# Routing steps in other places, every second scatter from ScalarE's copies, half of P's sums with the exponentials, norm 2 written once

## Chip, core and metric

The kernel runs on one core of one Trainium2 chip. The time is device microseconds from the start to the end of the program on that core. In the text PE is TensorE, DVE is VectorE, ACT is ScalarE, POOL is GpSimd and SP is SyncE; each takes its own instructions strictly in the order in which they are written.

## The reference

One transformer layer over 16 images of 114 tokens (36 patches, one class token, 77 text tokens) with 192 channels, in float32:

```
h = concat([patch_embed(x) + pos, txt], axis=1)                  # 16 x 114 x 192
h = h + attn(layernorm(h))      # 12 heads of 16, qkv plus gated low-rank adapters (8 experts of rank 8)
h = h + ffn(layernorm(h))

def ffn(t):                                                      # 1824 tokens
    scores = sqrt(softplus(t @ gate_w))                          # 8 experts
    idx = top_2(scores + gate_bias)
    w = scores[idx] / max(sum(scores[idx]), 1e-6)
    expert(t, W1, W2, W3) = (silu(min(t @ W1, 10)) * clip(t @ W3, -10, 10)) @ W2     # inner size 768
    return expert_shared(t) + sum over the two chosen experts e of w[e] * expert_e(t)
```

## The kernel before

**Attention.** Sixteen steps, one for each image n. A step on PE holds the scores of image n (L483, L493), its values (L502), the turned rows of image n + 1 (L431) and the turned normalised rows x2 of image n - 1 (L439), the adapters' and the gate's product (L448), the router's logits of image n - 1 (L455), the transposes of the softmax P in two halves (L509), the transpose of the adapter's product (L464, it waits for DVE's L1075), P times V (L521), queries and keys of image n + 1 (L471) and the projection (L537, it waits for DVE's L1123). The matmuls of the shared expert, for pairs of images and from step 2 on, stand between them (L562, L566, L575). ACT makes the exponentials of P, six heads at a time (L830), and copies out of PSUM; DVE makes the row sums of P (`sum_p`, L1102, once for each half), the norms, the residual (L1131) and the routing; POOL makes the two small operations of each reciprocal standard deviation (`rstd_of`, L944 and L947), the square root of the router's scores (L953) and the scatters.

**Routing.** The images go in five groups of 4, 4, 3, 3 and 2. Of each group DVE takes softplus as a series (`softplus_a`, `softplus_b`), POOL the square root, DVE the first choice, the second choice with the running counts (`picks`), the shares (`weights`), and, after three small matmuls that rank the tokens (`rank`, L547 to L549), the rows' places (`place_rows`, which ends with `slots`, L1282). Tables at the top (`SOFT_A`, `FIRST_CHOICE` and so on) say in which step which part of which group stands. Each token's row (its weight, its number, its 192 normalised values) is then scattered twice into the buffer `xs`, at the place of its first and of its second expert.

**Scatters.** Until image 10 both scatters read the same SBUF row, whose weight differs: POOL issues the first (L957), waits until it has landed, writes the second weight into the row (L980) and issues the second (L961). This `seconds(n - 1)` stands at the start of POOL's step, ahead of both `rstd_of`. For the last five images ACT copies the rows into `second` after the last step (L854), and the two scatters follow each other without a wait.

**Fill.** Rows of `xs` that the first eleven images left free are written with filler by SP, eight DMAs of 582 KB (L341). SP issues them once `place_rows` of the third group is done and once image 14's residual is (`h2_done`, for which its loop waits first). The scatters of images 11 to 15 wait for their landing (`fill_out`), as they may overwrite filler.

**Routed experts.** After the last scatter has landed SP loads the rows of 36 tiles of 128 tokens, and the three matrices of each tile's expert run on PE (L696, L704, L719); POOL adds the results into the output by indirect DMA.

## Time and profile before

| | |
|---|---|
| time, median of 3 runs | 571.76 us (571.37 to 573.18) |
| time of the profiled execution | 572.19 us |
| its span, first to last instruction | 570.3 us |
| PE busy | 521.0 us, 91% of the span |
| DVE / ACT / POOL busy | 309.1 / 218.1 / 151.2 us |
| attention, to the end of step 15's PE work | to 259.2 us |
| from there to the first matmul of a routed expert | 259.2 to 302.4 us |
| 36 routed tiles | 302.4 to 558 us, about 7.1 us each |

An attention step begins here with PE's first matmul of the scores. A row of the timeline gives start and length in us, engine, line, operation, output and inputs and the count of instructions merged into the row; in brackets stand the idle time of the engine before it and what ended that. In the table of stretches each engine has its busy time and its instructions in the stretch; the granted clock of PE (1.00 is 2.4 GHz, 0.50 is 1.2 GHz), the share of the DMA engines and GB/s stand last. A busy PE is not yet a PE at its peak; where two steps with the same matmuls differ in length, the longer one waited.

### The profile page before, as it was taken

What the parts mean: (1) busy time and instruction counts of PE and PEld (TensorE: products, weight loads), DVE (VectorE), ACT (ScalarE), POOL (GpSimd) and SP (SyncE); (2) the same over time, 40 slices, a digit from 0 to 9 for tenths busy, and PEclk for the clock granted to TensorE, in tenths of its full rate; (3) what the DMA queues carried; (4) which work ended last, traced back from release to release, by engine and by line L of the source; (5) the groups of instructions that cost most, each with busy time, mean ns of one, the idle gap of its engine ahead of it and who ended that gap; (6) DMA issues with size and microseconds to landing.
All of it is one profiled execution on the core that took longest, in us unless ns stands there. A gap on an engine that the chain in (4) does not pass through costs nothing.

```text
span 570.3 us, 11066 instructions
## 1 busy us (share of the span) xinstructions
PE 521.0 (91%) x3370; PEld 385.2 (68%) x3371; DVE 309.1 (54%) x926; ACT 218.1 (38%) x657; POOL 151.2 (27%) x188
## 2 busy tenths in 40 slices
PE   4897999999989999984867999999999999999993
PEld 2776677778758787863654666666666666666662
DVE  2476667879877898883661333333333333333331
ACT  1354545455425545541102333333333333333330
POOL 0011101050236324347730222222222222222222
PEclk9898989999989999996887999999999999999998
DMA  7602333333322100197123333333333333333321
GB/s 257 182 18 76 104 104 104 111 109 108 114 77 72 27 19 5 36 240 158 46 80 86 79 83 84 83 84 82 85 84 83 84 83 83 83 83 83 83 41 15
DMA packets 42295, 50.17 MB, mean 88 GB/s; under 512 B 5473, under 2 KB 33878, under 8 KB 42134
## 3 DMA queue, kind: packets, MB, share of 16 engines
q1 hardware_dynamic: 33404, 42.67, 25.6%
q0 software_dynamic: 7744, 6.40, 8.0%
q10 hardware_dynamic: 1114, 0.68, 0.4%
q8 instruction: 19, 0.31, 0.2%
q14 instruction: 14, 0.11, 0.1%
HBM read 35.85 MB, written 13.77 MB: 87 GB/s over the span
## 4 chain that ended last, share of the span: by engine, by line
PE 70%; DVE 14%; DMA 5%; issue 5%; POOL 3%; ACT 2%; SPq 1%; POOLq 0%; DVEq 0%; ACTq 0%
PE ps L696 17%; PE ps L719 13%; PE ps L704 9%; PE ps L710 4%; PE ps L562 4%; PE ps L566 3%; PE ps L471 2%; PE ps L575 2%; DVE psum_r L1102 2%; PE ps L537 2%; ACT prob L830 2%; PE ps L509 2%; PE ps L502 1%; PE ps L521 1%; DMA xs<-rows,slot 1%
## 5 line engine op out<-in xcount | busy, mean ns | idle before, releaser
L1452 DVE TENSOR_SCALAR ubuf<-ps 128x384 f32<-128x384 f32 x72 | 39.9, 555 | 133.6 <-PE ps L704 133.6
L1026 POOL DMA_INDIRECT acc<-yout,idx x36 | 56.5, 1568 | 200.2 <-DVE meta L1464 102.1
L696 PE MATMUL ps<-w,xT 128*128 x288 | 106.7, 494 | 0.9 <-ACT xT L917 0.9
L719 PEld LDWEIGHTS ps<-wdn,hTs 128*128 128x128 f32 x432 | 69.2, 190 | 20.0 <-issue 20.0
L719 PE MATMUL ps<-wdn,hTs 128*128 x432 | 79.8, 335 | 0.7 <-ACT hTs L911 0.7
L911 ACT COPY hTs<-ps 128x384 f32<-128x384 f32 x72 | 34.3, 478 | 110.4 <-PE ps L710 110.4
L696 PEld LDWEIGHTS ps<-w,xT 128*128 128x128 f32 x288 | 50.1, 194 | 21.6 <-issue 3.1
L704 PE MATMUL ps<-wtail,xT 64*128 64x384 f32 x288 | 56.2, 508 | 0.0
L944 POOL TENSOR_TENSOR st<-st,cst 114x1 f32<-114x1 f32 x32 | 8.1, 253 | 163.7 <-DVE st L1136 92.3
L830 ACT ACTIVATE prob<-ps,smx 114x114 f32<-114x114 f32 x192 | 50.4, 408 | 0.1
L562 PE MATMUL ps<-x2p,wsh 128*128 128x228 f32 x192 | 49.9, 386 | 0.0
L907 ACT ACTIVATE gbuf<-ps 128x384 f32<-128x384 f32 x72 | 35.3, 490 | 12.1 <-PE ps L704 7.2
L562 PEld LDWEIGHTS ps<-x2p,wsh 128*128 128x128 f32 x192 | 36.0, 204 | 1.7 <-issue 1.1
L704 PEld LDWEIGHTS ps<-wtail,xT 64*128 64x128 f32 x288 | 24.8, 186 | 16.7 <-issue 7.5
L566 PE MATMUL ps<-x2p,wst 64*128 64x228 f32 x192 | 33.9, 432 | 0.0
L1470 DVE TENSOR_SCALAR yout<-ps,meta 128x192 f32<-128x192 f32 x36 | 15.0, 418 | 29.4 <-PE ps L719 29.4
L836 ACT COPY probT<-ps 114x684 f32<-114x684 f32 x32 | 25.1, 785 | 12.2 <-PE ps L509 12.1
L915 ACT COPY xT<-ps 128x128 f32<-128x128 f32 x36 | 9.5, 265 | 52.7 <-PE ps L690 52.7
L1020 POOL CAST idx<-meta 128x1 uint32 (+1 forms) x36 | 27.7, 768 | 7.6 <-DVE meta L1464 7.6
L1097 DVE TENSOR_REDUCE smx<-ps 114x6 f32<-114x684 f32 x32 | 26.3, 865 | 5.2 <-PE ps L493 5.2
L845 ACT ACTIVATE gbuf<-ps 128x456 f32<-128x456 f32 x24 | 13.6, 568 | 39.6 <-PE ps L566 39.6
L509 PE MATMUL ps<-cst,prob 114*114 114x114 f32 x192 | 25.6, 270 | 2.2 <-ACT prob L830 2.2
(167 smaller groups left out, 866.5 us busy)
## 6 DMA issues: line engine op xcount, KB each, us to landing
wtail<-in_w SPq DMA_DIRECT2D x72, 192.0 KB, 3.1
w<-in_w SPq DMA_DIRECT2D x16, 384.0 KB, 4.1
xs<-filler SPq DMA_DIRECT2D x8, 582.0 KB, 8.2
wdn<-in_w SPq DMA_DIRECT2D x8, 576.0 KB, 6.1
xin<-xs SPq DMA_DIRECT2D x36, 97.0 KB
w<-in_patches SPq DMA_DIRECT2D x1, 1332.0 KB, 11.0
acc<-hsum SPq DMA_DIRECT2D x12, 85.5 KB
h<-in_txt SPq DMA_DIRECT2D x15, 57.8 KB
```

Of the source, the lines that this page charges most:

```text
L509: last = nc.tensor.transpose(bank(a // 3)[0:N, (a % 3) * N:(a % 3 + 1) * N], prob[0:N, a * N:(a + 1) * N], ident[0:N, 0:N])
L562: mm(bank(up_banks(k)[up])[:, to], wsh[:, up * I + at:up * I + at + P], x2p[p % 2][:, 0, :], start=True, stop=False)
L566: last = mm(bank(up_banks(k)[up])[:, to], wst[part, at:at + P], x2p[p % 2][part, 1, :], start=False, stop=True)
L696: mm(ps[:, 2 * up + half, 0:HALF], xT[s][:, 0, :], w13[:, e, at:at + HALF], start=True, stop=False)
L704: mm(ps[:, 2 * up + half, 0:HALF], xT[s][part, 1, :], wtail[s][part, half * HALF:(half + 1) * HALF], start=False, stop=True).then_inc(done, 1)
L719: last = mm(ps[:, 6, 0:D], hT[half][:, k, :], wdn[:, e, kk * D:(kk + 1) * D], start=(kk == 0), stop=(kk == I // P - 1))
L830: last = nc.scalar.activation(prob[0:N, a * N:(a + 1) * N], bank(a // 3)[0:N, (a % 3) * N:(a % 3 + 1) * N], ACT.Exp, bias=smx[n % 2][:, a: ...
L907: nc.scalar.activation(gbuf[half][:, 0:HALF], ps[:, half, 0:HALF], ACT.Silu).then_inc(silu_done, 1)
L911: cp(hT[half][:, :, :].rearrange("p k n -> p (k n)"), ps[:, 4 + half, 0:HALF]).then_inc(rhT_done, 1)
L1020: pool.tensor_copy(idx[s][:, :], meta[:, bass.ds(t, 1), ID]).then_inc(idx_done, 1)
L1026: pool.indirect_dma_start(acc[:, :], bass.IndirectOffsetOnAxis(idx[s][:, 0:1], 0), yout[s][:, :], None, compute_op=ALU.add).then_inc(y_out ...
L1452: V.tensor_scalar(ubuf[half][:, 0:HALF], ps[:, 2 + half, 0:HALF], -LIMIT, LIMIT, ALU.max, ALU.min)\
```

## The change

1. Each part of the routing gets a place (step, and within it EARLY, ahead of the logits' copy; LATE_IN, after the shared expert's sum; END). Softplus is cut into three parts. The first two groups are placed a step sooner (step 7 and 11, was 8 and 12), and POOL's square root stands at the start of a step.
2. ACT copies every image's rows into `second` (16 images, was 5), the second weight goes there, and both scatters of an image are issued one after the other with no wait for a landing. The copies of single weights (L980) are gone. Of the last images, 8 and 9 are scattered at the start of step 15, and 10 after the fourth group's square root; 11 before the last square root, 12 to 15 after it.
3. P's second half is summed by ACT as it takes the exponentials (`accum_out`); DVE sums the first half alone, and the second half's exponentials no longer wait for DVE's sums.
4. Norm 2 is written once, 192 columns (was 192 and then 64 of them again for the doubled half). PE turns 128 and 64 columns; ACT copies the turned rows out in two copies (was one), and a third copy of 64 partitions doubles them (`x2T_again`), for which the shared expert's first matmul of a pair waits.
5. In step 15 the first choice of the fourth group moves in front of the residual, and after it the work for the last group's softplus goes ahead of the shared expert's; the buffers `hbuf1` and `yout` lie in `probT` now.

```diff
+EARLY, LATE_IN, END = range(3)
-SOFT_A = {5: 0, 9: 1, 12: 2, 15: 3}
-SOFT_B = {6: 0, 10: 1, 13: 2, 15: 3}
+SOFT_A = {(4, END): 0, (8, END): 1, (12, EARLY): 2, (14, END): 3}
+SOFT_B = {(5, EARLY): 0, (9, EARLY): 1, (12, LATE_IN): 2, (15, EARLY): 3}
+SOFT_C = {(5, LATE_IN): 0, (9, LATE_IN): 1, (12, END): 2, (15, EARLY): 3}
+ROOT = {6: 0, 10: 1, 13: 2, 15: 3}
-FIRST_CHOICE = {7: 0, 11: 1, 14: 2}
-SECOND_CHOICE = {8: 0, 12: 1, 14: 2}
-SHARES = {8: 0, 13: 1, 14: 2}
-FIRST_SCATTERS = {8: (0,), 9: (1,), 10: (2,), 11: (3,), 13: (4, 5), 14: (6, 7), 15: (8, 9, 10)}
+FIRST_CHOICE = {(6, LATE_IN): 0, (10, LATE_IN): 1, (13, LATE_IN): 2}
+SECOND_CHOICE = {(7, EARLY): 0, (11, EARLY): 1, (14, EARLY): 2}
+PLACE = {7: 0, 11: 1, 14: 2}
+SHARES = {(7, LATE_IN): 0, (11, LATE_IN): 1, (14, LATE_IN): 2}
+SCATTERS = {8: (0, 1), 9: (2, 3), 12: (4, 5), 14: (6, 7), 15: (8, 9)}
...
+                if k % ROUNDS == 0 and c == 0:
+                    pe.wait_ge(x2T_twice, 2 * p + 2)
...
-                cp(x2p[n // 2 % 2][:, :, n % 2 * N:(n % 2 + 1) * N], bank(6)[:, X2T0:X2T0 + N2].rearrange("p (c n) -> p c n", c=2))\
-                    .then_inc(x2T_done, 1)
+                at = slice(n % 2 * N, (n % 2 + 1) * N)
+                cp(x2p[n // 2 % 2][:, 0, at], bank(6)[:, X2T0:X2T0 + N])
+                cp(x2p[n // 2 % 2][0:PP, 1, at], bank(6)[0:PP, X2T0 + N:X2T0 + N2]).then_inc(x2T_done, 1)
+            def x2T_again(n):
...
+                act.wait_ge(x2T_done, n + 1)
+                cp(x2p[n // 2 % 2][PP:P, 1, at], x2p[n // 2 % 2][0:PP, 1, at]).then_inc(x2T_twice, 1)
...
             def p_exp(n, half):
                 act.wait_ge(smax, 2 * n + half + 1)
-                if n >= 1:
-                    act.wait_ge(p_summed, 2 * n - 1 + half)
+                if n >= 1 and half == 0:
+                    act.wait_ge(p_summed, n)
...
-                                                ACT.Exp, bias=smx[n % 2][:, a:a + 1])
+                                                ACT.Exp, bias=smx[n % 2][:, a:a + 1],
+                                                accum_out=psum_r[n % 2][:, 0, a:a + 1] if half else None)
...
-            def seconds(n):
...
-                    pool.wait_ge(scat1, 16 * (out[-1] + 1))
-                for m in out:
-                    pool.tensor_copy(rows[:, m, WT:WT + 1], w2nd[:, m:m + 1]).then_inc(weighted, 1)
...
+            def scatter(n):
...
+                pool.wait_ge(weights, g + 1)
+                pool.wait_ge(slots, g + 1)
+                if n >= B - TAIL:
+                    pool.wait_ge(fill_out, 16 * E)
+                pool.indirect_dma_start(xs[:, :], bass.IndirectOffsetOnAxis(slot[:, 0, n:n + 1], 0),
+                                        rows[:, n, 0:ROW], None).then_inc(scat1, 16)
+                pool.wait_ge(staged, n + 1)
+                pool.indirect_dma_start(xs[:, :], bass.IndirectOffsetOnAxis(slot[:, 1, n:n + 1], 0),
+                                        second[:, n, :], None).then_inc(scat2, 16)
...
             def step(n):
-                seconds(n - 1)
+                for m in SCATTERS.get(n, ()):
+                    scatter(m)
+                if n in ROOT:
+                    square_root(ROOT[n])
+                if n == B - 1:
+                    scatter(10)
                 if n + 2 < B:
                     rstd_of(n + 2, mv1, 8, rstd1)
...
-            seconds(B - 1)
-            pool.wait_ge(fill_out, 16 * E)
-            tail(0)
-            tail(1)
+            scatter(11)
             square_root(len(GROUPS) - 1)
...
-            def sum_p(n, half):
+            def sum_p(n):
...
-                for at, src in ((X0, slice(0, D)), (ROW, slice(P, D))):
-                    last = V.tensor_scalar(rows[:, n, at:at + src.stop - src.start], h2(n)[:, src], st[:, n, 10:11],
-                                           st[:, n, 13:14], ALU.subtract, ALU.mult)
-                last.then_inc(x2_done, 1)
+                V.tensor_scalar(rows[:, n, X0:ROW], h2(n)[:, :], st[:, n, 10:11], st[:, n, 13:14], ALU.subtract, ALU.mult)\
+                    .then_inc(x2_done, 1)
...
+                else:
+                    first_choice(len(GROUPS) - 2)
                 residual(n)
...
-            first_choice(last - 1)
+            choose(last - 1, M2, 1)
             norm2(B - 1)
-            second_choice(last - 1)
+            running_picks(last - 1)
+            shares(last - 1)
             logit_copy(B - 1, last, GROUPS[last][0], logit_ps)
             absolute(last)
             place_rows(last - 1)
-            shares(last - 1)
-            shared_clip(z - 1, 2)
             softplus_a(last)
             softplus_b(last)
+            softplus_c(last)
+            shared_clip(z - 1, 2)
```

POOL around the end of attention, from step 15's first wait to the last square root. `rows<-w2nd` is a copy of second weights, `rt<-rt,cst` a square root (24 columns for the fourth group, 16 for the last), `st<-st,cst` the pair that makes a reciprocal standard deviation, here image 15's of norm 2. Before:

```order
L980 COPY rows<-w2nd 114x1 x2
L961 DMA xs<-rows,slot 17408x194 x2
L957 DMA xs<-rows,slot 17408x194 x3
L953 TENSOR_TENSOR rt<-rt,cst 114x24
L944 TENSOR_TENSOR st<-st,cst 114x1
L947 TENSOR_TENSOR st<-st,cst 114x1
L980 COPY rows<-w2nd 114x1 x3
L961 DMA xs<-rows,slot 17408x194 x3
```

After, from the last scatter of image 9 on:

```order
L980 DMA xs<-second,slot 17408x194
L967 TENSOR_TENSOR rt<-rt,cst 114x24
L977 DMA xs<-rows,slot 17408x194
L980 DMA xs<-second,slot 17408x194
L958 TENSOR_TENSOR st<-st,cst 114x1
L961 TENSOR_TENSOR st<-st,cst 114x1
L977 DMA xs<-rows,slot 17408x194
L980 DMA xs<-second,slot 17408x194
L967 TENSOR_TENSOR rt<-rt,cst 114x16
```

The two weight copies, each behind a landing, are gone. Ahead of the fourth group's root now stand four scatters in a row (images 8 and 9). Between it and image 15's pair stand two scatters, where before none stood; and ahead of the last root stand the two of image 11, where before the second scatters of images 8 to 10 and all four of images 11 and 12 stood.

ACT in step 7, between the copy of image 8's turned rows and the first of P's transposed copies. `x2p<-ps` copies the turned rows of image 6, `gbuf<-ps` is the shared expert's activation, `st<-ps,st` the gate's exponential. Before:

```order
L794 COPY xT_0<-ps 128x228
L798 COPY x2p<-ps 128x2x114
L830 ACTIVATE prob<-ps,smx 114x114 x6
L845 ACTIVATE gbuf<-ps 128x456
L830 ACTIVATE prob<-ps,smx 114x114 x6
L803 ACTIVATE st<-ps,st 114x8
L836 COPY probT<-ps 114x684 x2
```

After:

```order
L796 COPY xT_0<-ps 128x228
L801 COPY x2p<-ps 128x114
L802 COPY x2p<-ps 64x114
L839 ACTIVATE prob<-ps,smx 114x114 x6
L808 COPY x2p<-x2p 64x114
L855 ACTIVATE gbuf<-ps 128x456
L839 ACTIVATE prob,psum_r<-ps,smx 114x114 x6
L812 ACTIVATE st<-ps,st 114x8
L846 COPY probT<-ps 114x684 x2
```

One more copy stands ahead of the first half's exponentials and one ahead of the second half's, and each exponential of the second half has a sum to write.

DVE in step 7, from the maxima of the scores to the copy of the logits and on to the adapter's product `xh<-ps,st`, for which PE's L464 waits. Before:

```order
L1097 TENSOR_REDUCE smx<-ps 114x6 x2
L1160 TENSOR_SCALAR ubuf<-ps 128x456
L1149 COPY lg<-ps 114x8
L1068 TENSOR_REDUCE st<-ps 114x1
L1056 BN_STATS st<-h 114x6
L1059 BN_AGGR st<-st 114x2
L1102 TENSOR_REDUCE psum_r<-prob 114x6
L1154 SCALAR_TENSOR_TENSOR gbuf<-gbuf,ps 128x456
L1073 RECIPROCAL st<-st 114x1
L1075 SCALAR_TENSOR_TENSOR xh<-ps,st 114x64
```

After, to the copy of the logits and the one row behind it; from there to `xh` the rows follow as before:

```order
L1146 TENSOR_SCALAR ubuf<-ps 128x456
L1221 TENSOR_REDUCE rs<-rt 114x4
L1222 TENSOR_TENSOR rt<-rt,rs 114x32
L1223 TENSOR_TENSOR rt<-rt,cst 114x32
L1224 TENSOR_REDUCE rs<-rt 114x4
L1225 TENSOR_TENSOR rt<-cst,rs 114x32
L1242 TENSOR_TENSOR before<-rt 114x32
L1243 TENSOR_TENSOR before<-before 114x32
L1244 TENSOR_TENSOR before<-before 114x32
L1135 COPY lg<-ps 114x8
L1055 TENSOR_REDUCE st<-ps 114x1
```

Eight operations of the second choice stand in front of the logits' copy now (they stood at the same place of step 8).

## Rows read from the trace of the kernel before

**Rows 1.** The page: shares of the span in the chain that ended last.

```profile
PE 70%; DVE 14%; DMA 5%; issue 5%; POOL 3%; ACT 2%; SPq 1%; POOLq 0%; DVEq 0%; ACTq 0%
```

**Rows 2.** Stretches: step 4; steps 7+8, 9+10, 11+12, 13+14; step 15; the tail.

```profile
78.39:92.46 14.07, 14.07 (x126) 11.37 (x124) 10.98 (x29) 7.82 (x26) 1.48 (x5) 1.00 0.32 106
121.52:150.49 28.97, 28.97 (x254) 23.50 (x252) 25.35 (x82) 14.95 (x50) 3.16 (x8) 1.00 0.34 109
150.49:183.05 32.56, 29.99 (x249) 23.51 (x247) 24.79 (x72) 14.82 (x49) 13.50 (x15) 0.95 0.34 108
183.05:212.44 29.39, 29.34 (x254) 23.57 (x252) 25.56 (x84) 14.94 (x50) 8.74 (x15) 1.00 0.10 25
212.44:242.70 30.26, 29.73 (x254) 23.55 (x253) 26.53 (x90) 14.94 (x50) 11.62 (x14) 1.00 0.07 19
242.70:259.18 16.48, 13.87 (x106) 10.49 (x104) 12.09 (x42) 5.87 (x18) 8.10 (x10) 0.90 0.97 240
259.18:302.44 43.26, 25.88 (x117) 19.68 (x117) 23.04 (x102) 5.98 (x15) 24.93 (x22) 0.77 0.35 89
```

**Rows 3.** Timeline of step 9, POOL and PE: start, length, instruction, idle before it.

```profile
158.99 0.18 POOL L980 COPY rows<-w2nd 114x1 f32<-114x1 f32 x1 [5.22 <-DMA xs<-rows,slot]
...
165.31 0.91 PE L537 MATMUL ps<-ow_sb,oT 128*114 128x192 f32 x4 [2.57 <-DVE oT L1123]
```

**Rows 4.** Timeline of step 7, DVE, ACT and PE around P's second half.

```profile
126.44 0.17 DVE L1149 COPY lg<-ps 114x8 f32<-114x8 f32 x1 [0.23 <-PE ps L455]
...
126.58 1.65 ACT L830 ACTIVATE prob<-ps,smx 114x114 f32<-114x114 f32 x6
...
128.16 0.32 ACT L803 ACTIVATION_READ_ACCUMULATOR st<-ps,st 114x1 f32 x1
128.25 0.85 ACT L836 COPY probT<-ps 114x684 f32<-114x684 f32 x1
...
128.72 0.28 DVE L1075 SCALAR_TENSOR_TENSOR xh<-ps,st 114x64 f32<-114x64 f32 x1
...
128.96 0.75 PE L509 MATMUL ps<-cst,prob 114*114 114x114 f32 x6
...
129.55 0.26 PE L464 MATMUL ps<-cst,xh 114*128 114x114 f32 x1
```

**Rows 5.** SP's fill, line L341: length, first and last start, time to landing.

```profile
L341 SPq DMA_DIRECT2D xs<-filler x8: 372/380/567, 242.8 to 255.6; - x8
...
DMA to landing us min/median/max: 4.1/8.2/10.8
```

**Rows 6.** Timeline of the tail, all engines, from step 15 to the first row load.

```profile
253.09 0.33 POOL L980 COPY rows<-w2nd 114x1 f32<-114x1 f32 x2 [6.43 <-DMA xs<-rows,slot]
...
266.91 0.61 PE L439 MATMUL ps<-cst,rows 114*128 114x114 f32 x2 [7.73 <-issue]
...
269.47 1.35 ACT L854 COPY second<-rows 114x193 f32<-114x193 f32 x5
...
273.13 1.12 POOL L957 DMA_INDIRECT xs<-rows,slot  x1 [1.39 <-DVE second L1269]
...
278.55 2.95 POOL L953 TENSOR_TENSOR rt<-rt,cst 114x16 f32<-114x16 f32 x1
...
281.53 0.17 DVE L1241 TENSOR_TENSOR rt<-rt,cst 114x16 f32<-114x16 f32 x1 [3.07 <-POOL rt L953]
...
286.48 0.17 DVE L1282 CAST slot<-rs 114x4 uint32<-114x4 f32 x1
...
287.54 1.12 POOL L957 DMA_INDIRECT xs<-rows,slot  x1 [3.23 <-DVE slot L1282]
...
292.08 1.51 POOL L961 DMA_INDIRECT xs<-second,slot  x1 [0.30 <-issue]
...
297.89 1.98 SPq L355 DMA_DIRECT2D xin<-xs  x2
```

**Rows 7.** First scatters, whole run: length in ns, min/median/max, first and last start.

```profile
L957 POOL DMA_INDIRECT xs<-rows,slot x16: 1112/1118/1377, 152.4 to 290.7; - x16
```

More of the change, by code:

```diff
@@ L1007, in _ @@
                 step(n)
-            seconds(B - 1)
-            pool.wait_ge(fill_out, 16 * E)
-            tail(0)
-            tail(1)
+            scatter(11)
             square_root(len(GROUPS) - 1)
-            for k in range(2, TAIL):
-                tail(k)
+            for n in range(12, B):
+                scatter(n)
             def add_rows(t, s):
@@ L1307, in step @@
                     embedded(3)
[L1308 to L1313 removed]
+                routing(n, EARLY)
                 if n >= 1:
@@ L1364, in step @@
                     embedded(4)
-                if n == 14:
-                    shares(SHARES[n])
+                routing(n, END)
             dve.wait_ge(pos_done, 1)
```

144 lines of the change are left out of this document (57 added, 87 removed).

## The prediction

> **What bounds the kernel now.** I read the chain of waits first: PE holds 70% of the span, DVE 14%, DMA, issue and POOL together 13% [rows 1]. So the kernel is PE's work, and a change that removes none of it can only give back time in which PE waits. The table of stretches shows where. Step 4 takes 14.07 us with PE busy throughout: that is a step at PE's own pace. Steps 7+8, 9+10, 11+12 and 13+14 take 28.97, 32.56, 29.39 and 30.26 us [rows 2], so twice 14.07 = 28.14 leaves 0.8, 4.4, 1.2 and 2.1 us, part of which is PE work too (the three rank matmuls, 0.5 us a group). Step 15 and the tail to the first routed tile last 16.48 and 43.26 us, and in the tail PE is busy for 25.88 of the 43.26 [rows 2]. The routed tiles run on as they are; the change touches nothing in them but where two buffers lie. So three places matter: the steps with scatters, the steps into which routing is moved, and the tail.
>
> In step 9 the cause is plain: POOL waits 5.22 us until a first scatter has landed, `rstd_of` stands behind that, DVE's norm 1 behind this, and PE's projection comes 2.57 us late [rows 3]. The tail has the same pattern and more: POOL waits 6.43 us for the landing of images 6 and 7, then issues three scatters and the fourth root before image 15's `rstd_of`; PE sits idle for 7.73 us before it can turn image 15 at 266.91. From there: places of the fourth group, POOL's scatters from 273.13, the last root at 278.55, DVE's choice from 281.53 to the places at 286.65, POOL's last scatters from 287.54 to 292.08, the row load at 297.89 [rows 6].
>
> **The change part by part.**
>
> *Scatters without a wait, steps 9+10.* POOL's step now opens with four scatters, each 1.12 us [rows 7] and 0.30 us apart [rows 6], 5.7 us in all, and no landing. They are issued in the time in which POOL stood idle before norm 1's figures came. The 2.57 us go, and with them what followed (PE's clock is 0.95 over the two steps, it fell to the lower level behind the wait [rows 2]). I take 14.65 + 14.1 = 28.75 against 32.56: **-3.8 us**. If the four scatters were not hidden, the cost would be what they overrun norm 1's figures, under 1 us.
>
> *ACT's share of the sums.* The one accumulator read in the trace starts at 128.16 and the next instruction at 128.25: 0.09 us of ACT's time, though its row is 0.32 long [rows 4]. Six of them delay the second half by 0.56 us. The copy of turned rows in two costs +0.06 (two of half the columns against one; bounds 0 and 0.25), the doubling copy 0.19; the bound above is the five staging copies, (1.35 - 0.35) / 4 = 0.25 each [rows 6]. Together P's second half is ready 0.8 us later. In step 7 its last exponential ends at 126.58 + 1.65 = 128.23 and PE turns it at 128.96: 0.73 us of room, of which a signal needs some 0.05. So an odd step loses about 0.06 ahead of the first half and 0.06 at the second; the gate's exponential is later too, and the adapter's product (ends 129.00, PE wants it at 129.55 [rows 4]) is then about 0.15 late. I take **0.3 us for an odd step**, nothing for an even one, where more PE work stands between the halves. DVE loses one of two sums and one norm write a step; that shortens no step that PE already fills, but it pays for the routing that is moved in behind it. Steps 0 and 1 hold little PE work, there I let the whole delay through: 0.5 + 0.6 = **+1.1**. The 11 more staging copies (0.25 each) stand at ACT's end of a step, where it waits for PE.
>
> *Second choice EARLY in odd steps.* In steps 7 and 11 eight dependent operations (about 0.21 each: 27 of the same kind fill 281.53 to 286.65 [rows 6]) stand ahead of the logits' copy, 1.7 us. DVE waits 0.23 there now, and PE has 0.55 of room at the adapter's product [rows 4]: about 0.9 us of waiting is new, in place of the 0.3. Each of the two steps also takes over 0.5 us of rank matmuls from the step behind it, and loses about 0.2 of waiting at the projection. So 7+8 come to 15.6 + 14.07 = 29.7 (**+0.7**), 11+12 to 15.55 + 14.1 = 29.65 (**+0.25**). Three softplus parts of five operations (EARLY in step 5 and 9) fall under the same room but for 0.1. 13+14 lose the late norms that group 2's old places made: 14.45 + 14.9 = 29.35 (**-0.9**). Steps 2 to 6 I set to nothing (step 3 +0.25, step 5 -0.3).
>
> Attention: -3.8 + 1.1 + 0.7 + 0.25 - 0.9 = **-2.7 us**.
>
> *The tail.* POOL no longer waits at 253.09. From about 244 it issues four scatters (5.7), the fourth root (24 columns; 2.95 x 24 / 16 = 4.4 at most [rows 6]) and two more scatters (2.8): image 15's `rstd_of` is done near 257.5, and PE turns image 15 near 258 instead of at 266.91. By the same 6.2 us as now (266.91 to 273.13) image 11 could be scattered at 264.2. But that scatter waits for the fill. Its last DMA is issued at 255.6 and the longest landing is 10.8 us [rows 5]: 266.4, or 23.7 us behind the start of step 15. SP issues the fill once image 14's residual is done, in both kernels, and the DMA engines are full while it runs (share 0.97 over step 15 [rows 2]), so this end moves with step 15 and not before it. **The fill is what comes last now**, and behind that wait on POOL stand image 11's two scatters and the last square root. From 266.4: 0.9 to the scatter (as from the places' end at 286.65 to 287.54), 2.6 for two scatters, 2.95 for the root, 5.15 for DVE's choice and places: 278.0, against 286.65 [rows 6]. What follows (four scatters, landing, row load, first tile) is the same in both. **-8.7 us.** DVE's other work up to there (fourth group's picks, shares and places, the last softplus, five shared expert operations) is some 11 us and fits between 257.5 and 273. PE has the last pair's matmuls; its waits of 2 us at 256 and of 2 to 4 us for the shared expert's product may leave it at the lower clock, as it is 0.77 over the tail now [rows 2]. Then the last group's rank matmuls, which stand behind that work in PE's queue, come up to 3 us late. I take **+0.7** for that.
>
> Sum: -2.7 - 8.7 + 0.7 = -10.7 on the profiled execution's 572.19 us: 561.5. That run stands 0.4 above the median of 571.76, so I predict **561.0 us**.
>
> **Two rules of the Trainium skill.** First the rows: the first scatters take 1112, 1118 and 1377 ns at least, in the middle and at most [rows 7], though DVE is busy for 54% to over 80% of the stretches around them. The Trainium skill, "SBUF — State Buffer" (the port table and its practical consequences), says that VectorE and GpSimd share a pair of ports, that an instruction of VectorE with two SBUF inputs contends with a GpSimd instruction that reads SBUF, and that the one that comes second is blocked. By that rule the scatters that now stand among softplus operations would be longer; with every one at the 1.38 us maximum the eight on the tail's path cost 2 us more. The rows speak against it, and it is a rival below. Second, PE's idle 7.73 us are followed by a stretch at the lower clock; the Trainium skill, "TensorE: Matmul & The Clock Gate", Part 1, says that the throttled state is the default and that activity lifts it. The trace agrees, and this is the reason behind the 0.7.
>
> **The rivals.**
>
> *A: the accumulator reads don't overlap (slower).* If each costs its row of 0.32 us and not 0.09, P's second half is 2.2 us late instead of 0.8, and all sixteen steps wait: about 1.1 to 1.4 us each, 17 us more, **578 us**. It decides from about 0.22 us a read, where the gain of 10.7 is used up. Against it: in the trace the next instruction starts 0.09 behind the read. For it: that next one is a copy, not another exponential that sums.
>
> *B: the fill doesn't hold the tail.* Were it in by 262, image 11 would go at 264.2 rather than 267.3: 3 us less, **558 us**. Against it: the landing of 10.8 us, and no fewer bytes to move but one scatter.
>
> *C: attention gives nothing and PE's clock costs its 3 us.* The routing operations make new waits in steps 5, 7, 9 and 11 that eat the 2.7: 572.2 - 8.7 + 2.5 to 3 = 566 less 0.4, **565.5 us**. For it: DVE is busy for 25.35 of 28.97 us in steps 7+8 already [rows 2].
>
> *D: scatters lengthen as they are packed* (the first rule above): **563 us**, with the end of the fill unmoved.
>
> *E: it does not do what it says*: POOL's scatters are held by another wait (`staged`, `slots`) and norm 1 is late as now. Then the 3.8 stay: **565 us**. Against it: the places are done a step ahead of their scatters, and the staging copy a step after its image.
>
> **How the numbers follow.** Forecast 0.55, A 0.06, B 0.12, C 0.15, D 0.05, E 0.04, and 0.03 for something not named. The forecast's own spread is 558.5 to 563.5. The range takes in B and C: 556.5 to 566.5. About 0.3% (1.7 us) can be told from no change; faster by more 0.90, within it 0.04, slower 0.06 (A).
>
> **What the profile after would show.** POOL: no idle of 5 or 6 us for a landing, four scatters in a row at the start of steps 8, 9, 12, 14 and 15; a wait for the filler ahead of image 11's scatter, near 23.7 us after step 15's start. PE: 14.1 to 14.7 us in steps 9 and 10; 15.5 us in steps 7 and 11 with a wait for `xh`; the idle 7.73 us gone down to about 2. ACT: accumulator reads about 0.09 us apart from what follows. The tail from the end of step 15's scores to the first tile some 9 us shorter. I am wrong if steps 2 to 15 take more time in sum than before (A or C), or if the last root starts before 24 us behind step 15's start (B).

## The result, and the profile after

The changed kernel takes **563.13 us** (median of 4 runs, 560.99 to 564.13) beside 571.94 us for the kernel before on the same chip: a ratio of 0.984, with a 95% interval from 0.980 to 0.987. It is faster by 8.8 us. The forecast was 561.0 us with a range of 556.5 to 566.5. The profiled execution after took 562.37 us with a span of 560.4 us (before: 572.19 and 570.3).

The chain of waits first, the line that answers to [rows 1], shares of the span by engine:

```profile
PE 77%; DMA 6%; ACT 5%; DVE 3%; SPq 3%; issue 3%; POOL 2%; POOLq 0%; ACTq 0%; DVEq 0%
```

DVE's share has fallen from 14% to 3% and PE's has risen from 70% to 77%. ACT has gone from 2% to 5%: that is new, and the experiments come back to it. Now the stretches, the same ones as in [rows 2] (from, to and length in us, then busy time of PE, weight loads, DVE, ACT and POOL, then granted clock, DMA share, GB/s): step 4, steps 7+8, 9+10, 11+12, 13+14, and all from the start of step 15 to the first routed tile.

```profile
78.66:92.99 14.33, 14.33 (x126) 11.47 (x124) 10.03 (x27) 8.98 (x35) 1.48 (x5) 1.00 0.32 104
...
122.08:151.94 29.86, 29.52 (x255) 23.54 (x253) 22.58 (x73) 17.33 (x68) 8.04 (x13) 1.00 0.38 118
151.94:181.04 29.10, 28.98 (x249) 22.90 (x247) 23.40 (x74) 17.24 (x67) 13.23 (x14) 1.00 0.38 121
181.04:211.04 30.00, 29.50 (x254) 23.53 (x252) 24.53 (x83) 17.32 (x68) 7.85 (x13) 1.00 0.09 25
211.04:240.65 29.61, 29.49 (x255) 23.54 (x253) 23.78 (x83) 17.32 (x68) 11.24 (x11) 1.00 0.07 20
240.65:292.76 52.11, 39.17 (x223) 29.97 (x221) 32.99 (x134) 12.42 (x40) 27.98 (x23) 0.84 0.56 143
```

By stage, in us (the starts of the steps are read from PE's first score matmul):

| stage | before | after | difference |
|---|---|---|---|
| up to step 0 | 21.46 | 21.75 | +0.3 |
| steps 0 to 3 | 56.93 | 56.91 | 0.0 |
| steps 4 to 14 | 164.31 | 161.99 | -2.3 |
| step 15 to the first routed tile | 59.74 | 52.11 | -7.6 |
| routed tiles to the end | 267.8 | 267.7 | -0.1 |

Step 9 on POOL, which answers to [rows 3], shows four scatters one behind the other and norm 1's figures behind them, with no wait for a landing; PE has no wait at its projection in this step:

```profile
153.27 1.17 POOL L977 DMA_INDIRECT xs<-rows,slot  x1 [0.30 <-issue]
154.74 1.12 POOL L980 DMA_INDIRECT xs<-second,slot  x1 [0.30 <-issue]
156.17 1.12 POOL L977 DMA_INDIRECT xs<-rows,slot  x1 [0.30 <-issue]
157.59 1.12 POOL L980 DMA_INDIRECT xs<-second,slot  x1 [0.30 <-issue]
158.73 0.20 POOL L958 TENSOR_TENSOR st<-st,cst 114x1 f32<-114x1 f32 x1
```

The tail on POOL, which answers to [rows 6]:

```profile
247.59 4.20 POOL L967 TENSOR_TENSOR rt<-rt,cst 114x24 f32<-114x24 f32 x1
...
254.99 0.61 POOL L961 TENSOR_TENSOR st<-st,cst 114x1 f32<-114x1 f32 x1
265.73 1.17 POOL L977 DMA_INDIRECT xs<-rows,slot  x1 [10.14 <-DMA xs<-filler]
267.20 1.12 POOL L980 DMA_INDIRECT xs<-second,slot  x1 [0.30 <-issue]
268.34 2.94 POOL L967 TENSOR_TENSOR rt<-rt,cst 114x16 f32<-114x16 f32 x1
...
277.83 1.12 POOL L977 DMA_INDIRECT xs<-rows,slot  x1 [0.85 <-issue]
```

What waits for that root is DVE's choice; on PE, the turn of image 15 and, behind the choice, the last rank matmuls:

```profile
271.32 0.17 DVE L1229 TENSOR_TENSOR rt<-rt,cst 114x16 f32<-114x16 f32 x1 [5.83 <-POOL rt L967]
```

```profile
256.18 0.29 PE L440 MATMUL ps<-cst,rows 114*128 114x114 f32 x1 [1.94 <-issue]
...
274.61 0.34 PE L547 MATMUL ps<-before,cst 114*114 114x16 f32 x2 [0.75 <-DVE before L1244]
```

Image 15 is turned at 256.18 after 1.94 us of idle time, where it was 266.91 after 7.73. POOL then has nothing to do for 10.14 us: it waits for the fill. This is the new bound that the prediction named, and it lets go 25.1 us behind the start of step 15. All that follows (two scatters, root, choice, last places at 276.95, last scatters from 277.83, row load at 288.19 where it was 297.89) hangs on it.

### The profile page after: what moved, and what is told of

It reads as the page before. It is cut to its first block, busy times and chain, and to the rows that moved or that the text cites. A ratio compares the mean times of both kernels' runs of the same rounds, so it can differ in the third digit from the quotient of the medians.

```text
span 560.4 us, 11176 instructions
## 1 busy us (share of the span) xinstructions
PE 519.9 (93%) x3370; PEld 383.8 (68%) x3371; DVE 293.1 (52%) x894; ACT 236.2 (42%) x796; POOL 149.4 (27%) x177
## 4 chain that ended last, share of the span: by engine, by line
PE 77%; DMA 6%; ACT 5%; DVE 3%; SPq 3%; issue 3%; POOL 2%; POOLq 0%; ACTq 0%; DVEq 0%
PE ps L698 17%; PE ps L721 13%; PE ps L706 9%; PE ps L564 5%; PE ps L712 4%; PE ps L471 4%; ACT prob L839 4%; PE ps L568 4%; PE ps L509 2%; PE ps L502 2%; PE ps L577 2%; DMA xs<-filler 2%; PE ps L521 2%; PE ps L537 2%; PE ps L483 2%
## 5 line engine op out<-in xcount | busy, mean ns | idle before, releaser
L1013 POOL DMA_INDIRECT acc<-probT,idx x36 | 56.4, 1568 | 200.2 <-DVE meta L1453 103.9
L925 ACT COPY hTs<-ps 128x384 f32<-128x384 f32 x72 | 34.4, 479 | 110.3 <-PE ps L712 110.3
L839 ACT ACTIVATE prob<-ps,smx 114x114 f32<-114x114 f32 x192 | 57.7, 361 | 0.4
L564 PE MATMUL ps<-x2p,wsh 128*128 128x228 f32 x192 | 47.1, 369 | 0.0
L564 PEld LDWEIGHTS ps<-x2p,wsh 128*128 128x128 f32 x192 | 34.5, 196 | 1.5 <-issue 1.1
L1459 DVE TENSOR_SCALAR probT<-ps,meta 128x192 f32<-128x192 f32 x36 | 15.0, 418 | 31.2 <-PE ps L721 31.2
L471 PE MATMUL ps<-xT,wa_sb 128*128 128x114 f32 x192 | 25.5, 282 | 0.5 <-ACT xT L817 0.5
```

What stands on the lines that cost most here:

```text
L471: last = mm(bank(b)[:, 0:N], wa_sb[:, c, col:col + P], xT1[n % 2][:, c, :], start=(c == 0), stop=(c == 1))
L564: mm(bank(up_banks(k)[up])[:, to], wsh[:, up * I + at:up * I + at + P], x2p[p % 2][:, 0, :], start=True, stop=False)
L839: last = nc.scalar.activation(prob[0:N, a * N:(a + 1) * N], bank(a // 3)[0:N, (a % 3) * N:(a % 3 + 1) * N], ACT.Exp, bias=smx[n % 2][:, a: ...
L925: cp(hT[half][:, :, :].rearrange("p k n -> p (k n)"), ps[:, 4 + half, 0:HALF]).then_inc(rhT_done, 1)
L1013: pool.indirect_dma_start(acc[:, :], bass.IndirectOffsetOnAxis(idx[s][:, 0:1], 0), yout[s][:, :], None, compute_op=ALU.add).then_inc(y_out ...
```

## The experiments

Each kernel was timed beside the kernel before; the medians of before moved between 569.6 and 573.5 us from one group of runs to the next. The first four steps, moreover, take between 56.9 and 60.4 us with the same code (last section), so effects under 2 us are read from the stretches of the profiles and not from the medians. From step 4 on, identical steps agree there within 0.03 us where nothing waits for a landing. Steps 9 and 10 of the kernel before do wait for one and do not agree: 32.56 us in its own profile, 31.08 in that of experiment 3, which has the same scatters and the same routing.

### 1. The scatters put back in the order of before

The first edit: `FIRST_SCATTERS` and the pair `firsts(n)`, `seconds(n)` again, each second behind a wait for its first's landing, but from ScalarE's copies.

```
-                for m in SCATTERS.get(n, ()):
-                    scatter(m)
-                if n in ROOT:
-                    square_root(ROOT[n])
-                if n == B - 1:
-                    scatter(10)
+                seconds(n - 1)
                 if n + 2 < B:
                     rstd_of(n + 2, mv1, 8, rstd1)
+                if n == B - 1:
+                    firsts(n)
+                if n in ROOT:
+                    square_root(ROOT[n])
                 rstd_of(n, mv2, 12, rstd2)
+                if n < B - 1:
+                    firsts(n)
```

> The changed kernel with the scatters back in the order of before (a first scatter at a step's end, its second at the next step's start behind a wait for the first's landing; in the tail images 11 and 12 ahead of the last root); routing in its new places, sums and copies as in the changed kernel. Theory (the landing waits on POOL are what the change took away, in steps 9 and 10 and ahead of image 15's norm): steps 9+10 go from 29.09 to about 32.5 us, TensorE's idle time ahead of image 15's turn from 1.9 to 7 us or more, the first routed tile stands 59 us or more behind the start of step 15 instead of 52.1: 572 to 574 us, no gain left. Rival (the new places of the routing carry half of the gain): 566 to 569 us.

It took 587.7 us (ratio 1.027, 1.016 to 1.037), more than the kernel before. The tail came back as foretold: the first routed tile stands 59.9 us behind step 15. But steps 6 and 10 took 19.2 and 22.3 us, each with a wait of PE for `oT` (3.26 and 5.83 us). That is the edit's own doing: the root stood behind `rstd_of(n + 2)`, and with the new places of the routing, DVE wants this root within the same step. So it says nothing of step 10. In step 9, where no root stands, POOL waited 5.19 us for the landing and the step took 14.97 us, only 0.2 more than in the changed kernel. That spoke against the theory, so it was run again with the root kept at the step's start:

```
+                if n in ROOT:
+                    square_root(ROOT[n])
                 seconds(n - 1)
                 if n + 2 < B:
                     rstd_of(n + 2, mv1, 8, rstd1)
```

> As the last run with the scatters in the order of before, but with the square roots kept where the changed kernel has them, at the start of POOL's step ahead of the waits (there they stood behind the first norm's figures and made steps 6 and 10 late by themselves). Theory (the landing wait on POOL is by itself what cost step 9 its 3.5 us): steps 9 and 10 together about 32.5 us. Rival (a wait of 5.2 us on POOL is covered, and it took VectorE's longer step, with the second half of P's sums and the routing behind norm 1, to make it show): 29.1 to 29.8 us. Both expect the tail as before, the first routed tile 58 to 60 us behind step 15, since there the waits stand ahead of image 15's norm: 570 to 574 us.

572.97 us (ratio 1.002, 0.999 to 1.006): the gain is gone. POOL in step 9 (image 0's second scatter) and in step 10 (the root and image 1's second scatter), then both steps as stretches:

```profile
162.06 1.15 POOL L1000 DMA_INDIRECT xs<-second,slot  x1 [5.68 <-DMA xs<-rows,slot]
...
170.75 5.46 POOL L967 TENSOR_TENSOR rt<-rt,cst 114x32 f32<-114x32 f32 x1
177.16 1.18 POOL L1000 DMA_INDIRECT xs<-second,slot  x1 [0.94 <-DMA xs<-rows,slot]
```

```profile
153.55:168.56 15.01, 14.89 (x125) 11.51 (x123) 12.22 (x41) 8.34 (x33) 4.34 (x7) 1.00 0.34 111
168.56:184.84 16.28, 14.57 (x125) 11.55 (x123) 11.15 (x33) 8.90 (x34) 9.33 (x8) 1.00 0.36 114
```

31.29 us, between the two theories (32.5 and at most 29.8). A landing wait of 5.68 us costs step 9 only 0.24 us; step 10, where the root of 5.46 us hides all of the landing but 0.94, loses 1.96 us, with a wait of PE for `oT` of 1.71. Yet norm 1's figures are about equally late in both, done 10.5 us into step 9 and 10.7 us into step 10. What differs is DVE's work between norm 1 and `oT`. First step 9 of the kernel before, then steps 9 and 10 of this one:

```profile
161.87 0.38 DVE L1063 TENSOR_SCALAR xh<-h,st 114x192 f32<-114x192 f32 x1 [1.93 <-POOL st L947]
...
164.86 0.40 DVE L1123 TENSOR_TENSOR oT<-ps,osum 128x228 f32<-128x228 f32 x1
```

```profile
164.11 0.38 DVE L1073 TENSOR_SCALAR xh<-h,st 114x192 f32<-114x192 f32 x1 [1.00 <-POOL st L961]
...
165.93 0.39 DVE L1134 TENSOR_TENSOR oT<-ps,osum 128x228 f32<-128x228 f32 x1
...
179.26 0.38 DVE L1073 TENSOR_SCALAR xh<-h,st 114x192 f32<-114x192 f32 x1 [2.12 <-POOL st L961]
...
182.21 0.39 DVE L1134 TENSOR_TENSOR oT<-ps,osum 128x228 f32<-128x228 f32 x1
```

From one to the other it is 1.82 us in step 9 of this kernel, where five operations of softplus stand between. It is 2.95 in step 10, where the first choice and two operations of the shared expert do, and 2.99 in step 9 of the kernel before, where nine operations of softplus do. So cutting softplus into three parts was part of step 9's gain.

The order of the scatters is worth 2.2 us in these two steps (31.29 to 29.10). The other 1.3 (32.56 to 31.29) is not shown to belong to the change. The kernel of experiment 3, which is the kernel before but for its logits, took 31.08 us for the same two steps:

```profile
150.01:166.06 16.05, 14.50 (x126) 11.57 (x124) 12.65 (x38) 7.13 (x24) 4.69 (x8) 1.00 0.32 104
166.06:181.09 15.03, 14.51 (x125) 11.60 (x123) 11.77 (x34) 7.69 (x25) 7.90 (x8) 1.00 0.39 124
```

There POOL waited 4.77 us in step 9, PE waited 1.55 at the projection, and the granted clock stayed at 1.00; in the profile before it was 5.22 and 2.57 us, and the clock fell. Between that kernel and this one, both with the old order, step 9 gains 1.0 us (16.05 to 15.01) and step 10, into which the root and the first choice have moved up, loses 1.2 (15.03 to 16.28).

The tail stands at 58.3 us. From step 4 to the first routed tile this kernel takes 222.5 us, the changed one 214.1, the one before 224.05: with the old order of the scatters 8.4 us come back, 6.2 of them in the tail.

### 2. The sums back on DVE

```
-                                                ACT.Exp, bias=smx[n % 2][:, a:a + 1],
-                                                accum_out=psum_r[n % 2][:, 0, a:a + 1] if half else None)
+                                                ACT.Exp, bias=smx[n % 2][:, a:a + 1])
...
                     gated(n + 1)
+                sum_p(n, 1)
                 row_sums(n)
```

> The changed kernel, but VectorE sums both halves of P again, as before, and no exponential sums. Theory (ScalarE's six accumulator reads, 0.09 us apart from what follows, delay the second half, and PE waits for it): odd steps 14.77 -> 14.3 to 14.5 us, step 3 16.29 -> 15.5, even steps 14.33 -> 14.25 at most, in all 2 to 3.5 us less than the changed kernel: about 560 us. Rival (VectorE's relief pays for it: its 0.86 us more a step make PE wait elsewhere, above all in steps 7 and 11 where the second choice was moved in): the steps stay or grow, 563 to 567 us.

561.25 us (ratio 0.984, 0.975 to 0.992). Steps 3, 4, 5 and 7:

```profile
63.63:79.27 15.64, 14.11 (x114) 10.38 (x112) 9.84 (x25) 7.80 (x27) 1.82 (x5) 0.89 0.29 95
79.27:93.47 14.20, 14.20 (x126) 11.47 (x124) 10.81 (x28) 8.48 (x29) 1.48 (x5) 1.00 0.33 105
93.47:108.01 14.54, 14.53 (x126) 11.55 (x124) 12.92 (x42) 7.79 (x27) 1.82 (x5) 1.00 0.33 102
122.43:137.97 15.54, 14.98 (x131) 12.13 (x129) 13.04 (x46) 7.89 (x27) 1.69 (x4) 1.00 0.31 97
```

Step 3 loses 0.65 us and steps 4 and 5 lose 0.13 and 0.23, less than expected; step 7 is unchanged at 15.54, now with more waiting for DVE: the rival holds there. Steps 4 to 14 give back 0.7 us in sum. In this kernel, then, moving half of the sums to ScalarE is no gain: it costs some 1.4 us with step 3. The median cannot show that (the ratio is that of the changed kernel). Why it reaches even steps is seen on ACT in step 4 of the changed kernel (first half, doubling copy, second half with its reads):

```profile
81.91 1.57 ACT L839 ACTIVATE prob<-ps,smx 114x114 f32<-114x114 f32 x6
83.50 0.28 ACT L808 COPY x2p<-x2p 64x114 f32<-64x114 f32 x1
83.81 0.36 ACT L839 ACTIVATE prob<-ps,smx 114x114 f32<-114x114 f32 x1
84.07 0.19 ACT L839 ACTIVATION_READ_ACCUMULATOR prob<-ps,smx 114x1 f32 x1
84.16 0.35 ACT L839 ACTIVATE prob<-ps,smx 114x114 f32<-114x114 f32 x1
```

Each read is followed by the next instruction after 0.09 us, as the prediction took it. But the doubling copy costs more than its 0.19: the last exponential of the first half starts at 83.11, and the next one at 83.81, so 0.70 us apart where two exponentials stand 0.24 apart. That is 0.46 us.

### 3. The logits over 64 rows

The changed kernel turns only 64 rows in the second chunk, so the logits' second matmul pair contracts over 64 rows instead of 128. The prediction gave this no price. It was tried alone, in the kernel before:

```
-                for c in range(2):
-                    last = mm(bank(6)[0:N, LG0:LG0 + E], x2p[n // 2 % 2][:, c, n % 2 * N:(n % 2 + 1) * N], gws[:, c, :],
+                for c, k in ((0, P), (1, PP)):
+                    last = mm(bank(6)[0:N, LG0:LG0 + E], x2p[n // 2 % 2][0:k, c, n % 2 * N:(n % 2 + 1) * N], gws[0:k, c, :],
```

> The kernel before, with one edit: the second matmul pair of the logits runs over 64 rows instead of 128. Theory (TensorE loses 0.07 us at each passage from 128 to 64 rows and back, which is what even steps lose in the changed kernel): the logits' four instructions take 0.53 us up to the next instead of 0.37 in even steps, steps 4, 6 and 8 grow from 14.07 to 14.2 us, and the kernel by 0.6 to 2 us. Rival (the even steps' 0.26 us all come from ScalarE's longer work): no change, steps of 14.07.

Steps 4 and 6 went from 14.07 to 14.25 and 14.26 us, step 5 stayed (15.00); the whole kernel cannot be told from before (ratio 1.002, 0.998 to 1.005). PE at the logits in step 4, first in the kernel before, then in this one:

```profile
83.22 0.51 PE L455 MATMUL ps<-gws,x2p 128*114 128x8 f32 x4
83.58 0.78 PE L509 MATMUL ps<-cst,prob 114*114 114x114 f32 x6
```

```profile
82.15 0.60 PE L455 MATMUL ps<-gws,x2p 128*114 128x8 f32 x4
82.69 0.70 PE L509 MATMUL ps<-cst,prob 114*114 114x114 f32 x5
```

From the logits' start to the next instruction it is 0.36 before and 0.54 with 64 rows. There are two passages between, from 128 to 64 rows and back, some 0.08 us each, and no wait for another engine. The Trainium skill, "TensorEngine Tiling (Array Packing)", Key Properties of the tiling modes, says that changing the tiling mode drains TensorE. The trace fits that, but no run here shows that a matmul over 64 rows counts as such a change. The 0.18 us speak against this part of the change, and the prediction did not weigh them.

Then the other way, in the changed kernel: logits over all 128 rows (weights of rows 64 to 127 are zero), with ScalarE's doubling copy two exponentials later, behind the logits:

```
                 act.wait_ge(x2T_done, n + 1)
+                act.wait_ge(logit_ps, n + 1)
...
                 for a in range(6 * half, 6 * half + 6):
+                    if a == 8 and n >= 1:
+                        x2T_again(n - 1)
```

> The changed kernel with the logits over 128 rows again (the weights of rows 64 to 127 are zero, the rows hold the doubled image or an old one); ScalarE's doubling copy waits for the logits and stands two exponentials later. Theory (the even steps' 0.26 us are 0.19 for the logits' 64 rows and the rest the accumulator reads): even steps 14.32 -> 14.13 to 14.16 us, odd steps as they are, about 1.2 us less than the changed kernel over steps 4 to 15. Rival (the copy's wait stops ScalarE): steps of 14.4 or more.

564.32 us (ratio 0.983, 0.976 to 0.991). Even steps took 14.29 us, not 14.14: the logits were as short as before, and PE waited instead at P's second half. The two costs lie side by side in an even step, so that taking either alone away gives 0.03 to 0.13 us, and both together 0.26 and more (section 5). A third way, TensorE turning the 64 columns a second time into rows 64 to 127 (the added matmul alone):

```
...
+                mm(bank(6)[PP:P, X2T0 + N:X2T0 + N2], rows[:, n, X0 + P:ROW], ident[0:N, 0:N], start=True, stop=True).then_inc(x2T_ps, 1)
```

> The changed kernel, but TensorE turns the last 64 columns twice (once more by a matmul with the identity, into rows 64 to 127), so that ScalarE copies the turned rows in one instruction and doubles nothing, and the logits run over 128 rows again; VectorE still writes norm 2 once. Theory (the logits' 64 rows cost TensorE 0.16 us a step, ScalarE's two extra copies some 0.3 us of P's second half in odd steps): steps lose 0.16 at the logits, odd steps 0.2 to 0.3 more, and pay 0.1 to 0.2 for the extra turn; 1 to 3 us less than the changed kernel, 560 to 562 us. Rival (the copies are hidden): 563 us or up to 2 us more.

565.55 us (ratio 0.990, 0.986 to 0.993): even steps 14.54, odd steps 15.01 us. The extra matmul with the identity took 0.43 us of PE in each step rather than 0.1 to 0.2, more than the copies had cost.

### 4. What holds the tail

Three edits, two of them alone and all together. First the root ahead of image 11's scatter:

```
-            scatter(11)
             square_root(len(GROUPS) - 1)
+            scatter(11)
```

> The changed kernel, with the last square root ahead of image 11's scatter, so that it no longer stands behind the wait for the fill. Theory (the fill holds the tail through the root, but TensorE's last rank matmuls, which stand behind shared expert work until 273.9 us, are next): the root ends near 265.6 instead of 271.3, yet the last places come only 0.7 us earlier, about 562.4 us. Rival (the root alone sets the places): the places come 5 us earlier and the last scatters, which then stand behind six others on POOL, 3.5 us: about 559.6 us.

559.63 us (ratio 0.980, 0.973 to 0.987; the profile is of the longest of the five executions, 564.50 us). The root ended at 269.29, 25.1 us behind the start of step 15 at 244.20, but TensorE came to the last rank matmuls only at 276.90, without a wait:

```profile
273.90 0.93 PE L564 MATMUL ps<-x2p,wsh 128*128 128x228 f32 x4
...
276.90 0.37 PE L547 MATMUL ps<-before,cst 114*114 114x16 f32 x2
```

The last places stand 34.4 us behind step 15's start instead of 36.3, the first tile 50.3 instead of 52.1: 1.9 us, between theory and rival; TensorE's queue is the next bound, as the theory said.

The fill stands behind SP's loop over the images, so the loop is ended one image sooner:

```
-            for n in range(1, B):
+            for n in range(1, B - 1):
                 sp.wait_ge(h2_done, n)
```

> The changed kernel with the fill issued ahead of the wait for image 14's residual, 2.3 us sooner, and nothing else. Theory (the fill's end moves with its start, and behind it the scatter and the root; TensorE's queue is next): image 11's scatter 22.8 us behind the start of step 15 instead of 25.1, the last root at 25.4 (27.7), but the last rank matmuls no sooner than 33.2 (34.0), so the last places and the first routed tile come only 0.7 us earlier, about 562.4 us. Rival (the fill is held by the DMA engines' other work and ends when it did): no change.

562.16 us (2 runs; ratio 0.987, 0.979 to 0.995, so the whole time cannot be told from the changed kernel's; steps 0 to 3 took 3.5 us more in this profile). Image 11's scatter came 21.7 us behind step 15's start (265.83 of 244.13), and the first routed tile 48.1 us, 4.0 sooner. Theory and rival both fell short: the end of the fill moved by 3.4 us, and TensorE did not hold the places, because it ran the shared down projection at the full clock here (24 matmuls in 4.16 us) and partly at the lower one in the changed kernel's profile (6.62 us). The last places came 3.0 us sooner; the other 1.0 us lies between the places and the tile and was not separated.

Both, and the last rank matmuls between the two halves of that projection:

```
-            for m in range(2):
-                shared_down(z - 1, m)
+            shared_down(z - 1, 0)
+            pe.wait_ge(rank_read, last)
+            rank(last)
+            shared_down(z - 1, 1)
```

> The changed kernel with three edits in the tail: the last square root ahead of image 11's scatter, the last group's rank matmuls between the two halves of the shared expert's down projection, and the fill issued when image 13's residual and the places of group 2 are done (2.3 us sooner) rather than behind image 14's residual. Theory (fill, root and TensorE's queue hold the tail one behind the other): image 11's scatter 22.8 us behind the start of step 15 (25.1 in the changed kernel), the last places at 30 to 30.6 (36.0), the first routed tile at 46.5 to 47.5 (52.1): about 558 us. Rival (only the fill holds it and does not move, since the DMA engines are full): the first routed tile at 50 or later, 561 us or more.

558.47 us (ratio 0.975, 0.968 to 0.982). The tail on POOL:

```profile
263.69 2.91 POOL L967 TENSOR_TENSOR rt<-rt,cst 114x16 f32<-114x16 f32 x1 [6.95 <-DVE rt L1215]
266.82 1.18 POOL L977 DMA_INDIRECT xs<-rows,slot  x1 [0.23 <-issue]
...
279.68 1.12 POOL L980 DMA_INDIRECT xs<-second,slot  x1 [0.30 <-issue]
```

Ten scatters stand one behind the other and none waits. Step 15 starts at 241.81; the last places come 30.4 us behind it and the first routed tile 46.2, as expected. What waits now is the root, for DVE's softplus.

### 5. The second choice, and a kernel of all that helped

First groups 0 and 1 one step later:

```
-SECOND_CHOICE = {(7, EARLY): 0, (11, EARLY): 1, (14, EARLY): 2}
-PLACE = {7: 0, 11: 1, 14: 2}
+SECOND_CHOICE = {(8, EARLY): 0, (12, EARLY): 1, (14, EARLY): 2}
+PLACE = {8: 0, 12: 1, 14: 2}
...
-SCATTERS = {8: (0, 1), 9: (2, 3), 12: (4, 5), 14: (6, 7), 15: (8, 9)}
+SCATTERS = {9: (0, 1), 10: (2, 3), 13: (4, 5), 14: (6, 7), 15: (8, 9)}
```

> The changed kernel with the second choice, places and shares of groups 0 and 1 in steps 8 and 12 instead of 7 and 11 (scatters in 9, 10 and 13 instead of 8, 9 and 12). Theory (the second choice ahead of the logits' copy makes the adapter's product late in an odd step, by 0.2 to 0.4 us, and not in an even one, as group 2 shows in step 14): steps 7 and 11 go to 14.77 us, 8 and 12 to 14.85, in sum 0.6 us less than the changed kernel, about 562.5 us. Rival (VectorE is just as late in an even step): steps 8 and 12 at 15.0 or more, no change in sum.

572.45 us (10 runs, 566.83 to 578.84; ratio 0.995, 0.990 to 1.000), by the ratios some 6 us slower than the changed kernel. Steps 7 and 8 came as foretold, 14.77 and 14.84 us; steps 11 and 12 took 15.13 and 15.28 instead of 14.77 and 14.85. And images 2 and 3 were now scattered in step 10, where POOL also has the second root, 5.46 us, ahead of norm 1's figures: four scatters and a root are 11.2 us, and PE waits 3.75 us for `oT`. Step 13, with images 4 and 5 ahead of the third root, has the same wait, 2.31 us, and step 14 then ran at a granted clock of 0.77. In this profile, of an execution of 577.71 us, steps 10, 13 and 14 took 20.27, 19.54 and 18.89 us.

A better place is the end of steps 6 and 10, where DVE stands idle before norm 2 and the next scores: the five operations of the choosing go there, and only the three of the running picks stay in steps 7 and 11.

```
+SECOND_CHOICE = {(6, END): 0, (10, END): 1, (14, EARLY): 2}
+PICKS = {(7, EARLY): 0, (11, EARLY): 1, (14, EARLY): 2}
...
```

> The changed kernel with the three edits in the tail and the choosing of groups 0 and 1 at the end of steps 6 and 10; sums and logits as in the changed kernel. Theory: steps 7 and 11 from 15.54 and 15.69 to 15.3, the floor that the sums leave there (14.77 of an odd step and 0.52 of rank matmuls), 558 us; rival (the choosing at a step's end makes norm 2 late): 15.5 or more.

558.33 us (ratio 0.977, 0.973 to 0.982), not to be told from the 558.47 of the three tail edits alone; in the profile steps 7 and 11 took 15.28 us each, the floor that was named, 0.26 and 0.41 less than in the changed kernel. With the sums back on DVE and the logits over 128 rows besides:

> The changed kernel with the three edits in the tail (558.5 us), VectorE summing both halves of P, the logits over 128 rows, and of the second choice of groups 0 and 1 the choosing moved to the end of steps 6 and 10, where VectorE stands idle for 1.7 us, so that only the running picks stand ahead of the logits' copy. Theory (even steps are held by the accumulator reads and by the logits' rows together, so that either edit alone gains little and both give back 0.26; in steps 7 and 11 the second choice costs 0.7 us each): even steps 4 and 8 at 14.07, steps 7 and 11 at 14.9 to 15.1, steps 4 to 14 in sum 159.5 to 160.5 us (161.99 in the changed kernel), about 556.5 us in all. Rival (VectorE's 0.86 us more a step holds the odd steps): 161 to 162 us, 558 us.

**551.72 us** (median of 6, 550.12 to 554.31; ratio 0.965, 0.962 to 0.969), better than both kernels. Steps 4, 5 and 7, then step 15 to the first tile:

```profile
76.42:90.43 14.01, 14.01 (x125) 11.33 (x123) 10.89 (x28) 8.46 (x29) 1.48 (x5) 1.00 0.34 106
90.43:104.97 14.54, 14.48 (x126) 11.48 (x124) 12.90 (x42) 7.76 (x27) 1.82 (x5) 1.00 0.33 102
119.42:134.13 14.71, 14.71 (x132) 12.05 (x130) 12.95 (x46) 7.76 (x27) 1.74 (x4) 1.00 0.32 101
235.25:281.24 45.99, 35.91 (x223) 27.38 (x221) 34.21 (x134) 11.86 (x34) 27.27 (x22) 0.92 0.58 160
```

Steps 4 to 14 take 158.8 us in sum, 3.2 less than in the changed kernel, less than the theory asked for. The two edits that gave almost nothing alone give 0.3 us in step 4 together. In the profiles, 4.7 of the 6.7 us between this kernel and the one ahead of it stand in the first four steps (53.97 against 58.70 us), where the clock differs too (0.97 against 0.89); steps 4 to 14 and the tail give 2.9. How much of the 4.7 is the edits' work and how much the clock's was not separated.

## Why the prediction was right, point by point

- **The forecast held**: 563.1 against 561.0, inside its own spread of 558.5 to 563.5. Its sum was -10.7 on the profiled execution, which gave -9.8. The tail came by the mechanism that was named. The attention came near its sum in part by luck, as two terms below show.
- **The tail, -8.7 and +0.7 for PE's clock**: -7.6 from the start of step 15 (in experiment 3's profile the tail of the kernel before took 61.00 us, 1.3 more, at a granted clock of 0.77 and not 0.80). The fill was called the new last wait; it let the scatter go 25.1 us behind step 15's start, not 23.7 + 0.9 = 24.6, and the terms behind it held (root 2.94 against 2.95, choice to places 5.63 against 5.15). Experiment 4 shows the mechanism: with the fill's end 3.4 us sooner the places came 3.0 us sooner.
- **Attention, -2.7**: -2.05 at the start of step 15. Four of the terms were off, and partly against each other. *Steps 9+10*, -3.8: -3.5 came, but the order of the scatters brought 2.2 of it, and some 1.5 us of the 32.56 belong to the one execution that was profiled (31.08 in experiment 3). So the term hit by luck. The step that failed is "the 2.57 us go" with the landing alone: with a landing wait of 5.7 us experiment 1's step 9 still takes only 15.01. The other part was softplus on DVE, nine operations between norm 1 and `oT` before and five after, 1.2 us less, which the prediction did not count; and in step 10 the old order costs 1.96 us once the root and the first choice stand there (experiment 1), which it did not count either.
- **Even steps, set to nothing**: +0.26 each, for two reasons. The logits' 64 rows were not priced (0.18 us of PE by themselves), and the doubling copy on ACT, taken as 0.19, which no row gave, measured 0.46. So P's second half was ready 1.0 us later instead of 0.8, and an even step has no such room.
- **Steps 0 and 1, +1.1, and step 3, +0.25**: step 1 lost 0.4 and step 3 1.0 us, where PE has nothing between the two halves of P and waits 2.08 us for ACT (1.12 before). That steps 0 to 3 came out even is the clock, and luck: step 2 ran at 0.89 in the profile before and at 1.00 after, and in the seven experiment kernels whose first four steps are the changed kernel's these took 58.34 to 60.44 us, not 56.91.
- **Steps 7+8, 11+12, 13+14**: 29.86, 30.00 and 29.61 against 29.7, 29.65 and 29.35. The second choice did make new waits in 7 and 11 (PE waited 0.22 and 0.37 us for `xh`), and the even step beside each odd one adds its 0.26. Of the prediction's terms for them, 0.21 us for one of the eight operations is not what its rows give: 27 in 5.12 us are 0.19 each.
- **Rivals.** A fell: a read costs 0.09 us. B would have needed a fill that is in sooner, and experiment 4 made one: the places came 3.0 us sooner, as B said, and the first tile 4.0. C came in part: there were new waits in steps 7 and 11, and PE's granted clock was 0.84 from step 15 to the first tile, but the attention still gave 2 us, not nothing. D names 563, which is what was measured, but its mechanism is not in the rows: the first scatters take 1.15 us in the middle and 1.34 at most after, where [rows 7] had 1.12 and 1.38. The rule of the Trainium skill, "SBUF — State Buffer" (the port table and its practical consequences), does not show in them, though softplus operations ran beside. E did not come.

## What to carry to other kernels

A wait on an engine that is off the critical path costs what it overruns the slack of the work queued behind it, on the next engine too. Norm 1's figures came 10.5 and 10.7 us into two steps; that cost 0.24 us where DVE had 1.8 us to go from norm 1 to `oT`, and 1.96 us where it had 2.95. When a stall goes, follow the chain on to the next releaser, here fill, root, TensorE's queue, and take those out together. When two delays lie side by side in a stage, removing one shows almost nothing: try both before giving either up. And before a term is drawn from one profile of a step that waits for a landing, take the step from a second one: here it moved by 1.5 us.

## What was not expected of the hardware

Changing the rows of a matmul from 128 to 64 and back cost about 0.08 us each way, even in a queue of matmuls that wait for nothing (0.54 against 0.36 us in experiment 3). On ScalarE, a small copy from SBUF to SBUF between two runs of exponentials cost 0.46 us, more than its own row of 0.28 (experiment 2).

The first four steps do not take the same time twice. Step 2 of the changed kernel, and the same step, with the same instructions, in the kernel of the early fill:

```profile
48.05:62.37 14.32, 12.80 (x111) 9.54 (x112) 8.29 (x23) 8.35 (x33) 1.41 (x4) 1.00 0.23 76
```

```profile
49.30:66.14 16.84, 15.63 (x112) 11.83 (x112) 8.29 (x23) 8.33 (x33) 1.42 (x4) 0.80 0.20 64
```

The granted clock is 1.00 in the one, so 2.4 GHz throughout, and 0.80 in the other. In both, PE had stood idle before step 2 and again in it, 1.42 us and 0.88 us, by the same waits. Steps 0 to 3 took 56.91 us in the one and 60.44 in the other. In stages where PE waits often, a median of a few runs carries this difference.
